# One of four key groups gathered by GpSimd, and a new order of work in the fused edge stage of a two-layer graph network

## The diff under test

The first stage stores a float32 copy of the keys too (`kf_tab`, 264 columns, the last 8 of them zero). In the fused stage the second of the four pairs of each visit takes its keys from that table by two indirect gathers, so `keys(v, 1)` issues nothing on TensorE, and VectorE reads the gathered rows in SBUF where it read PSUM. The order on ScalarE now has the first two exponentials of an odd visit ahead of the gelus of the even visit before it; all four message products of a block stand in even visits, the second feed-forward product in odd visits, and the layer norms on VectorE one or two pairs later. The path for unsorted edges in the third stage uses one semaphore less, which these inputs do not run.

```diff
@@ -75,6 +75,7 @@
             basis, comp, loop_w, h_bias, gamma, beta, out):
 
     qv_tab = nc.dram_tensor("qv_tab", (NP, 2 * D), FP32).ap()
+    kf_tab = nc.dram_tensor("kf_tab", (NP, KW), FP32).ap()
     k_tab = nc.dram_tensor("k_tab", (NPAD, 3 * KW), BF16).ap()
     dst16 = nc.dram_tensor("dst16", (G, GE), I16).ap()
     bounds = nc.dram_tensor("bounds", (G, 2), FP32).ap()
...
@@ -253,6 +254,8 @@
                     j = b % NST
                     sp.wait_ge(qkv_taken, 2 * b + 1)
                     sp.dma_start(qv_tab[b * P:(b + 1) * P, :], qvst[:, j, :, :].rearrange("p c d -> p (c d)")).then_inc(stored[j], 16)
+                    sp.wait_ge(qkv_taken, 2 * b + 2)
+                    sp.dma_start(kf_tab[b * P:(b + 1) * P, :], kf[:, b % NK, :]).then_inc(stored[j], 16)
                     sp.wait_ge(kl_ready, b + 1)
                     sp.dma_start(k_tab[b * P:(b + 1) * P, :], kst[:, j, :, :].rearrange("p c d -> p (c d)")).then_inc(stored[j], 16)
                     if b == 1:
...
@@ -541,13 +545,14 @@
                     j = b % NST
                     dve.wait_ge(qkv_ready, b + 1)
                     if b >= NST:
-                        dve.wait_ge(stored[j], 32 * (b // NST))
+                        dve.wait_ge(stored[j], 48 * (b // NST))
                     if b >= NK:
+                        dve.wait_ge(stored[(b - NK) % NST], 48 * ((b - NK) // NST) + 48)
                         dve.wait_ge(r1_ready, b - NK + 1)
                         dve.wait_ge(sq_ready, 2 * (b - NK) + 2)
                     nc.vector.tensor_tensor(qvst[:, j, :, :], ps[:, 2 + b % 2, :].rearrange("p (c d) -> p c d", d=D), bq[:, 0::2, :],
                                             ALU.add).then_inc(qkv_taken, 1)
-                    nc.vector.tensor_tensor(kf[:, b % NK, :], ps[:, 4 + b % 2, 0:D], bq[:, 1, :], ALU.add).then_inc(qkv_taken, 1)
+                    nc.vector.tensor_tensor(kf[:, b % NK, 0:D], ps[:, 4 + b % 2, 0:D], bq[:, 1, :], ALU.add).then_inc(qkv_taken, 1)
 
                 def find_bounds():
                     dve.wait_ge(s_rows, 32)
...
@@ -766,6 +773,15 @@
 
             LASTV = G - 1
             LASTM = hid_of(LASTV)
+
+            def gathered(v, j):
+                return j == 1
+
+            def keys_before(v):
+                return sum(not gathered(a, j) for a in range(v) for j in range(PAIRS))
+
+            def keys_upto(v, j):
+                return keys_before(v) + sum(not gathered(v, i) for i in range(j + 1))
 
             def x_of(m):
                 return xs[:, m * D:(m + 1) * D]
...
@@ -989,7 +1006,7 @@
                     u = v % 2
                     w = window(v)
                     if v >= 2:
-                        sp.wait_ge(k_ready, PAIRS * (v - 1))
+                        sp.wait_ge(k_ready, keys_before(v - 1))
                     sp.dma_start(kwin[:, u, :], k_tab[bass.ds(w, WIN), :]).then_inc(kwin_in[u], 16)
 
                 def load_dst(v):
...
@@ -1071,6 +1088,21 @@
                             out=rowbuf[:, u * T + t, 0:2 * D], out_offset=None, in_=qv_tab,
                             in_offset=bass.IndirectOffsetOnAxis(ap=srcs[:, v * T + t:v * T + t + 1], axis=0)
                         ).then_inc(row_in[u * PAIRS + t // 2], 16)
+                        if t % 2 and gathered(v, t // 2):
+                            gather_keys(v, t // 2)
+                        if t == 3 and v >= 1 and out_of(v - 1) is not None:
+                            residual(out_of(v - 1))
+                        if t == 5 and before(v):
+                            shift_result(before(v) - 1)
+
+                def gather_keys(v, j):
+                    if v >= 2:
+                        pool.wait_ge(k_used, PAIRS * (v - 2) + j + 1)
+                    for t in (2 * j, 2 * j + 1):
+                        pool.indirect_dma_start(
+                            out=kg[:, v % 2, t % 2, :], out_offset=None, in_=kf_tab,
+                            in_offset=bass.IndirectOffsetOnAxis(ap=dsti[:, v * T + t:v * T + t + 1], axis=0)
+                        ).then_inc(kg_in[v % 2], 16)
 
                 def residual(m):
                     if m == 0:
...
@@ -1086,11 +1118,6 @@
 
                 for v in range(G):
                     gather(v)
-                    if out_of(v) is not None:
-                        m = out_of(v)
-                        residual(m)
-                        if m >= 1:
-                            shift_result(m - 1)
                 for m in range(LASTM, NBLK):
                     residual(m)
                 for m in range(LASTM - 1, NBLK):
...
@@ -1171,33 +1198,38 @@
                     hid, out, old = hid_of(v), out_of(v), before(v)
                     if v == FIRST:
                         act.wait_ge(s_w2, 16 * 10)
-                    weights(v, 0)
+                    if v == 0:
+                        weights(0, 0)
+                    if old is not None:
+                        relu(old)
+                    if v >= 1:
+                        take(v - 1)
+                    if v % 2 == 0:
+                        if old is not None:
+                            h1_features(old)
+                        weights(v, 1)
                     if old is not None:
                         keep_messages(old, 0)
-                    if v >= 1:
-                        take(v - 1)
-                    weights(v, 1)
+                        keep_h1(old)
+                    weights(v, 2)
                     if old is not None:
                         keep_messages(old, 1)
+                    weights(v, 3)
+                    if old is not None:
                         keep_messages(old, 2)
-                    weights(v, 2)
+                    if v + 1 < G:
+                        indicators(v + 1)
                     if old is not None:
                         keep_messages(old, 3)
                     if hid is not None:
-                        weights(v, 3)
                         y_features(hid)
                     if v + 1 < G:
-                        indicators(v + 1)
-                    if out is not None:
-                        relu(out)
-                    if hid is None:
-                        weights(v, 3)
+                        weights(v + 1, 0)
+                        if v % 2 == 0:
+                            weights(v + 1, 1)
                     if hid is not None:
                         gelu(hid, 0)
                         gelu(hid, 1)
-                    if out is not None:
-                        h1_features(out)
-                        keep_h1(out)
                 take(LASTV)
                 relu(LASTM)
                 h1_features(LASTM)
...
@@ -1244,11 +1276,16 @@
                 def keys(v, j):
 
                     u = v % 2
+                    if gathered(v, j):
+                        return
                     if j == 0:
                         pe.wait_ge(indT_ready, v + 1)
                         pe.wait_ge(kwin_in[u], 16 * (v // 2) + 16)
-                    if PAIRS * v + j >= 2:
-                        pe.wait_ge(k_used, PAIRS * v + j - 1)
+                    last_user = PAIRS * v + j - 2
+                    if last_user >= 0 and gathered(last_user // PAIRS, last_user % PAIRS):
+                        last_user -= 2
+                    if last_user >= 0:
+                        pe.wait_ge(k_used, last_user + 1)
                     tiles = indT[:, u, :].rearrange("p (e t) -> p t e", t=T)
                     for t in (2 * j, 2 * j + 1):
                         for c in range(3):
...
@@ -1329,36 +1366,45 @@
                     hid, out, old = hid_of(v), out_of(v), before(v)
                     if v == FIRST:
                         pe.wait_ge(s_w2, 16 * 10)
-                    if out is not None:
-                        feed(out)
                     keys(v, 2)
+                    if v % 2:
+                        keys(v, 3)
+                        add_up(v, 0)
+                        if out is not None:
+                            feed(out)
+                        add_up(v, 1)
+                        keys(v + 1, 0)
+                        turn(v + 1)
+                        add_up(v, 2)
+                        keys(v + 1, 1)
+                        add_up(v, 3)
+                        continue
+                    if v >= 1:
+                        carry(v - 1)
                     if old is not None:
-                        message(old, 2)
+                        turn_h1(old)
+                        message(old, 0)
                     add_up(v, 0)
                     keys(v, 3)
                     if old is not None:
-                        message(old, 3)
+                        message(old, 1)
                     add_up(v, 1)
                     if v + 1 < G:
                         keys(v + 1, 0)
-                    if hid is not None:
-                        turn_y(hid)
+                    if old is not None:
+                        message(old, 2)
```

(78 more changed lines are left out.)

## The program it belongs to

```python
h = relu(layernorm(x))
# layer 0
qkv = (layernorm_affine(h) @ Wqkv + bqkv)          # per node: q, k, v
scores = einsum('ehd,ehd->eh', q[src] * SCALE, k[dst])
e = exp(scores - segment_max(scores, dst)[dst])
agg = segment_sum(v[src] * (e / segment_sum(e, dst)[dst]), dst)
x1 = h + agg
x2 = x + x1 + gelu(layernorm_affine(x1) @ W_in + b_in) @ W_out + b_out
# layer 1
h1 = relu(layernorm(x2))
h_all = einsum('ni,rio->nro', h1, W)               # 8 messages per node
agg1 = segment_sum(h_all[src, edge_type], dst)
out = x2 + layernorm_affine(gelu(agg1 + h1 @ loop_w + h_bias + h1))
```

## Baseline

| | before |
|---|---|
| median of 3 runs | 1609.03 us (1605.42 to 1611.42) |
| the profiled execution's own time | 1613.33 us |
| its span | 1611.4 us |
| busy: PE / DVE / ACT / POOL | 73% / 56% / 28% / 55% |
| mean granted TensorE clock | 0.869 of full speed |

### One profiled run, no edit

One profiled execution on the slowest core, in us unless ns is written; L12 is line 12 of the kernel. 1 busy time (PEld: TensorE's weight loads), 2 busy tenths in 40 slices (PEclk: granted clock), 3 DMA queues, 4 the chain that ended last, 5 costly groups with the idle time before them and its releaser, 6 DMA issues. The chain is left out here.

```text
span 1611.4 us, 18545 instructions
## 1 busy us (share of the span) xinstructions
PE 1176.1 (73%) x5460; PEld 870.2 (54%) x5460; DVE 909.7 (56%) x2797; ACT 452.5 (28%) x1150; POOL 886.6 (55%) x960
## 2 busy tenths in 40 slices
PE   5874579999899998999899989365544565546644
PEld 2442467677667776677667765234333444434433
DVE  5664567776777677776777662114334442434334
ACT  4652124344344434444344433000000000000000
POOL 2655655554555555554555511466666666667661
PEclk9997889999999999999999999676767778667767
DMA  6548666666666666666666611233343443444332
GB/s 204 144 137 266 214 190 190 195 224 211 208 199 207 224 200 195 193 217 203 199 194 193 211 63 55 71 109 108 110 117 116 117 115 111 118 117 116 114 114 61
DMA packets 137074, 255.69 MB, mean 159 GB/s; under 512 B 40426, under 2 KB 85460, under 8 KB 134026
## 3 DMA queue, kind: packets, MB, share of 16 engines
q0 software_dynamic: 50176, 154.19, 32.4%
q1 hardware_dynamic: 85834, 99.10, 19.1%
q10 hardware_dynamic: 960, 1.18, 0.2%
HBM read 192.76 MB, written 61.63 MB: 158 GB/s over the span
## 5 line engine op out<-in xcount | busy, mean ns | idle before, releaser
L1070 POOL DMA_INDIRECT arena<-qv_tab,srcs x392 | 390.7, 997 | 344.2 <-PE ps L1266 250.5
L1664 POOL DMA_INDIRECT arena<-h_all,typs x392 | 375.3, 957 | 211.1 <-issue 139.3
L1728 PE MATMUL ps<-arena 128*128 128x256 f32 x784 | 253.2, 485 | 102.5 <-DMA arena<-h_all,typs 46.5
L1266 PE MATMUL ps<-arena 128*128 128x264 f32 x784 | 224.6, 411 | 86.4 <-DVE arena L1414 45.0
L1728 PEld LDWEIGHTS ps<-arena 128*128 128x128 f32 x784 | 189.1, 249 | 161.7 <-DVE arena L1772 35.7
L1266 PEld LDWEIGHTS ps<-arena 128*128 128x128 f32 x784 | 142.3, 197 | 136.7 <-issue 62.2
L1477 DVE TENSOR_TENSOR arena<-arena,ps 128x512 f32<-128x512 f32 x196 | 134.1, 684 | 120.4 <-PE ps L1255 97.4
L1321 PE MATMUL ps<-wrel,arena 128*128 128x512 f32 x400 | 189.0, 598 | 1.7 <-ACT arena L1159 1.7
L1255 PE MATMUL ps<-arena 128*128 128x264 bf16 x1176 | 172.2, 285 | 19.1 <-DVE arena L1398 16.9
L1255 PEld LDWEIGHTS ps<-arena 128*128 128x128 bf16 x1176 | 145.8, 145 | 49.6 <-DVE arena L1398 17.3
L1414 DVE TENSOR_TENSOR arena<-arena 128x512 f32<-128x512 f32 x196 | 134.0, 684 | 39.8 <-ACT arena L1127 37.5
(11 more groups left out here) (155 smaller groups left out, 1521.5 us busy)
## 6 DMA issues: line engine op xcount, KB each, us to landing
h_all<-arena SPq DMA_DIRECT2D x23, 1024.0 KB
arena<-dst SPq DMA_DIRECT2D x49, 256.0 KB
rel<-arena SPq DMA_DIRECT2D x77, 128.0 KB
arena<-k_tab SPq DMA_DIRECT2D x49, 198.0 KB
att<-arena SPq DMA_DIRECT2D x52, 132.0 KB, 5.9
qv_tab<-arena SPq DMA_DIRECT2D x25, 256.0 KB, 3.2
arena<-qv_tab,srcs POOLq DMA_INDIRECT x392
arena<-h_all,typs POOLq DMA_INDIRECT x392
```

The lines of the kernel that those rows point to most:

```text
L1070: pool.indirect_dma_start(out=rowbuf[:, u * T + t, 0:2 * D], out_offset=None, in_=qv_tab, in_offset=bass.IndirectOffsetOnAxis(ap=srcs[:, v ...
L1266: last = nc.tensor.matmul(ps[:, AGG, 0:AW], ind[:, v % 2, t, :], rowbuf[:, v % 2 * T + t, D:2 * D + H], start=(t == 0), stop=(v == 0 and t ...
L1664: pool.indirect_dma_start(out=rowbuf[:, u * T + t, :], out_offset=None, in_=h_all[0:N * R, :], in_offset=bass.IndirectOffsetOnAxis(ap=typs ...
L1728: last = nc.tensor.matmul(ps[:, 6 + u, 0:D], ind[:, u, t, :], rowbuf[:, u * T + t, :], start=(t == 0), stop=(v == 0 and t == T - 1))
```

## On the chip

The edit cost 3.8% of the run time.

The changed kernel takes 1669.68 us (median; 1660.77 to 1674.51) against 1608.46 us before: ratio 1.0379, 95% interval 1.0356 to 1.0401. It is slower by 61 us.

What follows compares the result with a forecast made beforehand. The prediction took TensorE, busy 182 of every 200 us, to set the pace in the fused stage. Its sum was 1609 - 33 (key products) - 25 (waits) + 4 (key store) = 1555 us, range 1530 to 1595.

Steps and rivals of the forecast that it cites:

- What is added is mostly beside the path: Fused stage: two more indirect gathers a visit, about 2 us on GpSimd idle nearly half its time; 13% more gathered bytes.
- The new gap that the prediction priced into its 25 us: Even visits: messages bunched with the hidden layer, where relu and its transpose open a gap; net gain counted 25 us.
- A quarter of the key products leaves TensorE: Fused stage, TensorE: 0.84 us saved a visit, 41 us over 49 visits, counted as 33 because matmul groups overlap.
- Most of the wait ahead of the sums goes: Sums over edges, idle 1.33 us a visit, about 60 us: two exponentials ahead of gelus remove most; net 25 us.
- The store of the float32 keys may cost 4: First stage: storing the float32 keys may add 4 us.
- The stated way to the other side: Even visits: late key products starve VectorE, which paces odd visits; about 1625 us; chance of slower overall 0.07.

## Afterwards

### Why the prediction was wrong

The prediction was 1555 us, faster by over 0.5%; the changed kernel takes 1669.68 us, 3.8% slower, 61 us above the kernel before. The main cause is where the new order puts the last message product of a block: directly ahead of the transposes of y, which need its PSUM bank, so that TensorE stands until ScalarE has copied it, 32.7 us in 400. With banks and order changed so that the transposes no longer wait for that product, and the gathers kept, the changed kernel took 1635.17 us, 35 us less. The second cause is the two added gathers a visit, which the prediction priced at nothing. Neither half brings the gain that was counted for it: with the new order alone, no key gathered, the kernel took 1704.91 us against 1609.45 us (25 us of gain had been counted), and with the gathers alone in the old order 1675.93 us (33 us of gain had been counted).

- **"What is added is mostly beside the path": the step that failed for the gathers.** It weighed them by GpSimd's idle time and by bytes. With the same gathers added to the kernel before as pure load, read by nobody, the kernel took 1701.10 us against 1618.52 us, ratio 1.0477. GpSimd was not full (busy 123 and 119 of 200 us) and no row was waited for in its steady visits. TensorE's signals came late instead: 108 were recorded over 0.4 us behind the modelled end of their instruction in 400 us, where the kernel before has 24; the late ones were 1.8 us late on average. With the old eight gathers issued in one burst, no byte more, the kernel took 1670.92 us against 1607.01 us (72 late signals). So bunching is enough, with no gather and no byte added. It bunches the issuing on GpSimd and the packets on the DMA engines alike, and no run parts the two.
- **The new gap that the prediction priced into its 25 us: the step that failed for the order.** It expected a gap behind the relu. The gap that came is elsewhere, at the transposes of y. In the changed kernel that is 3.0 us a block, of which about 2.2 us are the late signal of the last product; then the clock is 0.52 for a while. The same two steps side by side without extra gathers made TensorE wait 0.8 us. With the transposes freed, the changed kernel lost 3.8 us on the kernel before from visit 6 to visit 46 instead of 34.5, so this chain carries nearly all of the loss in the steady visits. How much of that the late signal adds is not shown: with the last message product moved directly ahead of the transposes in the kernel before, where its signal was on time, the kernel took 1645.26 us against 1609.45 us, 36 us more. There ScalarE, too, stands 3.2 us a block ahead of its next exponentials, and no run parts that from TensorE's own wait. And with the transposes freed, 69 signals were still late (59 in the changed kernel), with steady visits about as fast as in the kernel before, which suggests that the cost of a late signal depends on who waits for it. The gap behind the relu did come where all key products stayed on TensorE: 33.8 us in 400 ahead of the first message product.
- **"A quarter of the key products leaves TensorE", 33 us.** The busy time did fall, from 82.0 to 55.9 us in 400. But it was worth nothing: with that group left out altogether in the old order, with no gather in its place, the kernel took 1627.12 us against 1618.52 us. VectorE waited 64.9 us in 400 for exponentials instead of 19.8. That TensorE is busy 91% of the stage did not make it the bound that was taken from it: its waits for ScalarE and VectorE closed up again.
- **"Most of the wait ahead of the sums goes", 25 us with the new gap.** The first half was right in size: 32.6 us fell to 10.3 us. It was given back at the transposes of y. The reason given for the wait was shown in part: the profile puts 12.5 of the 32.6 us down to VectorE and 20.0 to nothing that it shows.
- **"The store of the float32 keys may cost 4".** It cost nothing visible: with the new order and the store, but no gathers, the first window sum was copied at 175.0 us, before at 174.7 us.
- **What it left out: the start.** With the gathers the first window sum comes 6.5 us later in the changed kernel, and visit 6 is 17 us late, 11.7 us with the transposes freed, 18.9 us with the gathers as pure load. Without gathers, in the new order, visit 6 is 3.3 us late.
- **The stated way to the other side** (bunched messages starve VectorE of key products, about 1625 us) had the sign. In the changed kernel VectorE waits 52.0 us for key products against 45.7, too little to be the cause. With the new order and all key products on TensorE it does starve (108.8 us), and that kernel took 1704.91 us.

The parts don't add up: the gather alone in the old order costs 4.0%, the order alone 5.8%, both together 3.8%. By the waits, the gather helps in the new order because it frees key products for which VectorE otherwise waits (52.0 us with it, 108.8 without).

Still open: by what path gathers make TensorE's signals late. The runs show a link to the length of the run of gathers, not the mechanism; spacing out the changed kernel's ten gathers was not tried, nor the new order with the transposes freed and no key gathered. The loss at the start is seen in the visits, but its share of waits was not isolated.

### What to carry to other kernels

Price an indirect gather on GpSimd by what it does to the others' signals, not by GpSimd's idle time: the pauses in a run of gathers, here the waits for each pair of buffers, were worth 64 us (1607.01 against 1670.92 us without them). Before counting an engine's saved busy time as time, look at which waits are at hand to fill it; here key products that took 58.7 instead of 82.0 us in 400 were worth nothing. And keep a product that another engine must drain from a PSUM bank away from the next user of that bank: with that done in the changed kernel, the transposes waited 1.3 us in 400 instead of 32.7, though as many signals came late.

### What the runs showed of the hardware

- A signal of TensorE normally appears 0.01 us behind the modelled end of its instruction. 1.5 us or more after GpSimd's last indirect gather 1 of 529 was over 0.4 us late, in four kernels, and none of 563 in the other five. Behind six or more gathers back to back 258 of 280 were (66 of 74, 85 of 88 and 107 of 118 in three kernels), but 39 of 79 in the kernel with the gathers alone in the old order; behind four or five it was 52 of 58 with the new order alone 19 of 55 in the kernel before, and none of 20 there with the last message product moved ahead of the transposes. So the link is there in most of them, and no one length of run decides. Instructions that follow on TensorE run on meanwhile: late signals of several can come out together (three within 0.1 us, at 424.15 to 424.25 us, with the gathers as pure load), so the records of TensorE show no stall where the next engine waits. The Trainium skill, "Perfetto Trace Analysis", section "Summary: the profiler window per engine type", says that for TensorE the end is estimated and the signal's way is not in the window; the traces agree, and here that hidden part was 2.25 us at the last message product of a steady block of the changed kernel.
- Waits that the profile puts down to "remote" ended in these stretches with a late signal of the core's own TensorE, 79.8 us of VectorE's waits in 400 us with the gathers as pure load: the release came too long after the modelled end to be matched with it. Not all of such a wait is lateness; in the one read closely it was 2.5 of 6.24 us.
